# A four-layer graph network on one core: node rows gathered on 128 partitions and written as 112 + 13, a reordered preparation, and another division in the attention tail

**Profile.** One profiled execution on the slowest core, in us unless ns is written; L12 is line 12 of the kernel. 1 busy time (PEld: TensorE's weight loads), 2 busy tenths in 40 slices (PEclk: granted clock), 3 DMA queues, 4 the chain that ended last, 5 costly groups with the idle time before them and its releaser, 6 DMA issues.

```text
span 8139.4 us, 155997 instructions
## 1 busy us (share of the span) xinstructions
PE 6510.2 (80%) x55617; PEld 4630.6 (57%) x55617; DVE 6162.3 (76%) x10190; ACT 2986.0 (37%) x4164; POOL 5540.3 (68%) x5155
## 2 busy tenths in 40 slices
PE   0399699799979979997999688677758888888882
PEld 0266599677767767776777677566633333333330
DVE  4644288588968968886888466455559999999997
ACT  0265200388767867885886100000001111111110
POOL 1377577677667767776776577677767777777771
PEclk9999799799989989998999666678879999898995
DMA  3254222233333333333333122211114444444442
GB/s 136 62 161 152 76 71 73 64 108 110 101 87 113 109 86 106 107 106 85 107 106 102 49 54 52 43 31 30 29 46 158 180 161 174 167 166 175 160 181 103
DMA packets 367602, 852.05 MB, mean 105 GB/s; under 512 B 180755, under 2 KB 282663, under 8 KB 330445
## 3 DMA queue, kind: packets, MB, share of 16 engines
q1 hardware_dynamic: 200109, 733.50, 24.8%
q0 software_dynamic: 162864, 63.51, 6.2%
q10 hardware_dynamic: 4464, 52.82, 1.6%
HBM read 393.01 MB, written 456.18 MB: 104 GB/s over the span
## 4 chain that ended last, share of the span: by engine, by line
DVE 24%; issue 22%; POOL 19%; ACT 14%; PE 12%; DMA 7%; DVEq 1%; ACTq 1%; SPq 0%; POOLq 0%
POOL arena L703 16%; PE ps L1041 7%; ACT arena L792 5%; ACT arena L787 5%; DVE arena L1795 4%; DVE arena L1824 4%; ACT ps L860 4%; DMA arena<-pick_index 3%; PE ps L1083 3%; POOL arena L716 3%; DVE arena L1838 3%; DVE arena L1815 2%; ACT arena L855 1%; DVE arena L1626 1%; DMA arena<-dst_rows,arena 1%
## 5 line engine op out<-in xcount | busy, mean ns | idle before, releaser
L703 POOL DMA_INDIRECT arena<-table,index x2759 | 2722.2, 987 | 1124.4 <-issue 812.0
L1041 PEld LDWEIGHTS ps<-arena 128*128 128x128 bf16 x40920 | 2133.7, 103 | 337.2 <-issue 88.5
L1041 PE MATMUL ps<-arena 128*128 128x80 bf16 (+1 forms) x40920 | 2234.2, 216 | 113.1 <-DVE arena L1491 79.7
L1083 PE MATMUL ps<-kW3s,arena 128*128 128x256 f32 x6448 | 1815.4, 404 | 107.4 <-ACT ps L860 56.2
L735 POOL DMA_INDIRECT arena<-table,index x806 | 1411.2, 1751 | 283.7 <-issue 247.9
L1083 PEld LDWEIGHTS ps<-kW3s,arena 128*128 128x128 f32 x6448 | 1093.5, 189 | 430.6 <-ACT ps L860 184.8
L1626 DVE TENSOR_TENSOR arena<-ps,arena 128x512 f32<-128x512 f32 x1612 | 1095.3, 686 | 237.3 <-PE ps L1083 234.5
L703 POOL DMA_INDIRECT arena<-rel,index x961 | 1008.4, 1049 | 377.0 <-issue 279.0
L787 ACT ACTIVATE arena<-arena,neg_lanes 128x1280 bf16<-128x1280 f16 x620 | 837.5, 1352 | 1015.2 <-DMA arena<-pick_index 976.4
L1228 PE MATMUL ps<-arena 128*128 128x512 f32 x1612 | 855.4, 688 | 339.4 <-DVE arena L1784 285.6
L1633 DVE TENSOR_REDUCE arena<-arena 128x32 f32<-128x512 f32 x1612 | 1080.5, 677 | 0.0
(11 more groups left out here) (298 smaller groups left out, 5941.1 us busy)
## 6 DMA issues: line engine op xcount, KB each, us to landing
arena<-h_dram SPq DMA_DIRECT2D x124, 1664.0 KB
sum_rows<-arena SPq DMA_DIRECT2D x62, 3328.0 KB, 10.5
peak_rows<-arena SPq DMA_DIRECT2D x62, 1664.0 KB, 17.1
arena<-table,index POOLq DMA_INDIRECT x3565, 5.6
h_dram<-arena ACTq DMA_DIRECT2D x31, 1664.0 KB
arena<-pick_index SPq DMA_DIRECT2D x124, 320.0 KB
sums<-arena SPq DMA_DIRECT2D x186, 208.0 KB
sums<-arena SPq DMA_DIRECT2D x62, 416.0 KB
```

The source lines that it names most:

```text
L703: nc.gpsimd.indirect_dma_start(r[:, u * C:(u + 1) * C], None, tables[st], bass.IndirectOffsetOnAxis(index[:, s, u:u + 1], 0))\
L1041: mm = nc.tensor.matmul(to, hot[s][:, near, c * P:(c + 1) * P], part[:, near, :], start=(near == 0 and q == 0), stop=(near == NEAR - 1 and ...
L1083: m = nc.tensor.matmul(ps[:, b, j * CC:(j + 1) * CC], h2s[s][:, (2 * i + j) * P:(2 * i + j + 1) * P], kW3s[:, :], start=False, stop=(j == ...
```

**Timings so far.**

- time, median of 3 runs: 8150.31 us (8145.44 to 8150.56)
- profiled execution, its own time: 8141.28 us
- its span: 8139.4 us
- busy share: TensorE 80%, VectorE 76%, GpSimd 68%, ScalarE 37%
- chain that ended last: VectorE 24%, issue 22%, GpSimd 19%, ScalarE 14%, TensorE 12%, DMA 7%
- L703, edge gathers on 128 partitions: 2759, 987 ns each
- L735, gathers of the attention, 128 partitions: 806, 1751 ns each
- L716, node gathers on 125 partitions: 200, 1218 ns each
- rel_hot store, 128 partitions, 744 KB: 3.16 us on the chain

**Reference program.**

```python
edge_index = jnp.stack([src, dst])
x = _layernorm(x + _L0_gnn_ref(x, edge_index, ...))       # two graph convolutions, 16 -> 48 -> 32, and a dense layer
x = _layernorm(x + _L1_gnn_ref(x, edge_attr_6, ...))      # 4 x: msg = einsum('ei,eio->eo', nodes[src], w); mean over dst
x = _layernorm(x + _L2_gnn_ref(x, edge_type_8, ...))      # 2 x: mean per relation (8) and dst, times W[r]
x = _layernorm(x + _L3_gnn_ref(x, edge_attr_16, ...))

def _L3_gnn_ref(feat, efeat, W_msg, b_msg, W_attn, b_attn, src, dst):
    w_m = (efeat @ W_msg + b_msg).reshape(E, in_f, -1)
    w_a = (efeat @ W_attn + b_attn).reshape(E, in_f, -1)
    h_src = feat[src][:, :, None]
    e1 = w_m * h_src
    e2 = w_a * h_src
    seg_max = jax.ops.segment_max(e2, dst, num_segments=N)
    ex = jnp.exp(e2 - seg_max[dst])
    denom = jax.ops.segment_sum(ex, dst, num_segments=N)
    attn = ex / denom[dst]
    ft = jax.ops.segment_sum(e1 * attn, dst, num_segments=N)
    return ft.sum(axis=1)
```

**Modification.**

- Tiles that receive node rows have 128 partitions; the index of the last three is 0. A blank row is added behind each table of sums, and a node without an edge gathers that row, so the multiplications by `has` go.
- Writes of 125 node partitions are made as two, of 112 and of 13.
- The preparation is reordered: six loads are waited for first, four rows of the destination list are gathered ahead, the counts and weights of the relations are put between them, and ScalarE makes the split of the edge attributes and the copies into the relation table.
- The attention's first chunk waits for its gathers in three parts; the row of ones comes from a memset; the index load of every third chunk moves behind its feature load.
- In the tail the reciprocal becomes an exponential of a negated logarithm on ScalarE and one Newton step on VectorE, in five groups of other sizes; VectorE no longer waits for the last chunk's stores.

```diff
-NODE_GROUP = 5
+NODE_GROUPS = ((0, 6), (6, 12), (12, 18), (18, 22), (22, 25))
+FIRST_X = ((0, 4), (4, 8), (8, J3))
+ROW_RING = 4
+SPRAY = 112
+FIRST_LOADS = 6
...
-        agg = carve(NP, NT, 32)
+        agg = carve(P, NT, 32)
...
+        SPLIT = ((0, SPRAY), (SPRAY, NP))
+
+        def node_rows(sp, to, frm, done):
+
+            rows_ = to.rearrange("(p t) c -> p t c", t=NT)
+            for p0, p1 in SPLIT:
+                sp.dma_start(rows_[p0:p1], frm[p0:p1]).then_inc(done, 16)
...
-                        sp.dma_start(rel_v[:, t0:t1, :], ysb[:, t0:t1, 0:w]).then_inc(rel_written, 16)
+                        for p0, p1 in SPLIT:
+                            sp.dma_start(rel_v[p0:p1, t0:t1, :], ysb[p0:p1, t0:t1, 0:w]).then_inc(rel_written, 16)
...
-                if before:
+                if before and s:
                     sp.wait_ge(x_gathered[s], third_of(k) * (16 * J3))
                     sp.dma_start(index3[:, s, :], src3[:, k, :]).then_inc(index3_loaded[s], 16)
                 if before:
-                    sp.wait_ge(wa_ready, k * J3 - (R3 - 1) * J3)
-                sp.dma_start(efTs[s][0:17, :], ef3[:, k, :]).then_inc(ef_loaded[s], 16)
+                    sp.wait_ge(wa_ready if s else scored, k * J3 - (R3 - 1) * J3)
+                sp.dma_start(efTs[s][0:16, :], ef3[0:16, k, :]).then_inc(ef_loaded[s], 16)
+                if before and not s:
+                    sp.dma_start(index3[:, s, :], src3[:, k, :]).then_inc(index3_loaded[s], 16)
...
-                if t >= 2:
-                    pool.wait_ge(pre_pe2, t - 1)
-                nc.gpsimd.indirect_dma_start(edge_rows[t % 2][:, :], None, dst_rows,
+                if t >= ROW_RING:
+                    pool.wait_ge(pre_pe2, t - ROW_RING + 1)
+                nc.gpsimd.indirect_dma_start(edge_rows[t % ROW_RING][:, :], None, dst_rows,
...
+            for i in range(3):
+                if i:
+                    act.wait_ge(ea_less, i)
+                nc.scalar.activation(ea_p[i], ea_all, ACT.Copy).then_inc(ea_split, 1)
...
+            for g, (t0, t1) in enumerate(NODE_GROUPS):
+                act.wait_ge(node_gathered[g], 16 * (t1 - t0))
+                nc.scalar.activation(inverse[:, t0:t1, :], node_att[0:NP, t0:t1, 0:CC], ACT.Ln).then_inc(log_made, 1)
+                act.wait_ge(log_made, g + 1)
+                nc.scalar.activation(inverse[:, t0:t1, :], inverse[:, t0:t1, :], ACT.Exp, scale=-1.0).then_inc(inverse_made, 1)
...
+            for t in range(NT + 1):
+                dve.wait_ge(pre_gather[t % ROW_RING], 16 * (t // ROW_RING + 1))
...
+                if t < REL:
+                    count_relation(t)
...
+                if REL < t <= 2 * REL:
+                    weigh_relation(t - REL - 1)
...
-                step(v.tensor_tensor(a, a, over_t(has[:, :], C), ALU.mult))
...
             for s in range(R3):
-                dve.wait_ge(rows_stored[s], 32 * len(range(s, N3, R3)))
+                if s != LAST:
+                    dve.wait_ge(rows_stored[s], 32 * len(range(s, N3, R3)))
...
-                step(v.tensor_tensor(den, den, over_t(has[:, :], CC)[:, t0:t1, :], ALU.mult))
-                step(v.tensor_tensor(den, den, over_t(nohas, CC)[:, t0:t1, :], ALU.add))
-                step(v.reciprocal(den, den))
-                step(v.tensor_tensor(num, num, over_t(has[:, :], CC)[:, t0:t1, :], ALU.mult))
+                step(v.tensor_tensor(den, den, about, ALU.mult))
+                step(v.scalar_tensor_tensor(out=den, in0=den, scalar=-2.0, in1=about, op0=ALU.add, op1=ALU.mult))
                 step(v.tensor_tensor(num, num, den, ALU.mult))
```

More of the change, by code:

```diff
@@ L268, in build @@
         nextsame = carve(P, COLS)
-        shared = at[0]
         ea_all = carve(P, EDIM * COLS); ea_p = [carve(P, EDIM * COLS, dt=BF16) for _ in range(3)]
[L271 to L274, removed]
         after = at[0]
-        at[0] = after - 9 * COLS
+        at[0] = after - 3 * (EDIM * COLS // 2)
         rel_hot_sb = carve(P, NCH * RP, REL, dt=BF16)
-        assert at[0] <= after - COLS
+        assert at[0] <= after
         at[0] = after
@@ L287, in build @@
         node_row = carve(P, N + 1)
-        edge_rows = [carve(NP, COLS) for _ in range(2)]
+        edge_rows = [carve(P, COLS) for _ in range(ROW_RING)]
         hits = carve(NP, COLS); hits_n = carve(P, N + 1)
@@ L305, in build @@
         prevlast_row = carve(P, P); wholerow = carve(P, P)
+        relf = [ea_all[:, r * COLS:(r + 1) * COLS] for r in range(EDIM)] + [iota_n[:, r * COLS:(r + 1) * COLS].bitcast(F32) for r in range(2)]
+        relsum = [iota_n[:, 2 * COLS:3 * COLS].bitcast(F32)] + [hits_n[:, r * COLS:(r + 1) * COLS] for r in range(3)] \
+            + [dsti[:, :].bitcast(F32), typei[:, :].bitcast(F32), srcTi[:, :].bitcast(F32), idxf]
+        back = far
         at[0] = 0
@@ L327, in build @@
         ea_ = carve(P, CC); eb_ = carve(P, CC)
-        node_att = carve(NP, NT, 2 * CC)
-        nohas = carve(NP, NT)
+        node_att = carve(P, NT, 2 * CC)
         summed = carve(NP, NT, 16); summed2 = carve(NP, NT, 16)
+        at[0] = 0
+        inverse = carve(NP, NT, CC)
+        assert at[0] <= J3 * 2 * CC
         colfirst, collast, nextfirst, spanval, partno, ones1, spaneq, spanneg = (small[:, i:i + 1] for i in range(8))
@@ L373, in build @@
         h2_stored = [sem(f"h2_stored{s}") for s in range(2)]; h2_loaded = [sem(f"h2_loaded{s}") for s in range(2)]
-        pre_dma = sem("pre_dma"); pick_stored = sem("pick_stored"); pre_gather = [sem("pre_gather0"), sem("pre_gather1")]
-        ea_split = sem("ea_split"); ea_stored = [sem(f"ea_stored{i}") for i in range(3)]; kW1_split = sem("kW1_split"); kW1_laid = sem("kW1_laid")
+        pre_dma = sem("pre_dma"); pick_stored = sem("pick_stored"); pre_gather = [sem(f"pre_gather{s}") for s in range(ROW_RING)]
+        ea_split = sem("ea_split"); ea_less = sem("ea_less"); rel_found = sem("rel_found"); first_loaded = sem("first_loaded"); dst_stored = sem("dst_stored"); next_loaded = sem("next_loaded"); ea_stored = [sem(f"ea_stored{i}") for i in range(3)]; kW1_split = sem("kW1_split"); kW1_laid = sem("kW1_laid")
         nexti_cleared = sem("nexti_cleared"); kb3_split = sem("kb3_split"); dstf_made = sem("dstf_made")
@@ L391, in build @@
         rows_stored = [sem(f"rows_stored{s}") for s in range(R3)]
-        tail_pe = sem("tail_pe"); tail_dve = sem("tail_dve"); tail_act = sem("tail_act"); tail_dma = sem("tail_dma")
+        blank_made = sem("blank_made"); blank_stored = sem("blank_stored"); x_first = [sem(f"x_first{j}") for j in range(len(FIRST_X))]
+        log_made = sem("log_made"); inverse_made = sem("inverse_made"); tail_pe = sem("tail_pe"); tail_dve = sem("tail_dve"); tail_act = sem("tail_act"); tail_dma = sem("tail_dma")
         tail_gather = sem("tail_gather"); tail_scatter = sem("tail_scatter"); tail_ready = sem("tail_ready")
         shift_made = sem("shift_made"); own_cleared = sem("own_cleared"); fixed = sem("fixed")
-        node_gathered = [sem(f"node_gathered{g}") for g in range(NT // NODE_GROUP)]
+        node_gathered = [sem(f"node_gathered{g}") for g in range(len(NODE_GROUPS))]
         DENSE = [(16, [(W1s[:, :], 48, 2)]), (48, [(W2s[:, :], 32, 2)]), (32, [(Wfcs[:, :], 16, 2)])] \
@@ L467, in _ @@
         def _(sp):
-            for to, frm in LOADS:
+            for to, frm in LOADS[:FIRST_LOADS]:
+                sp.dma_start(to, frm).then_inc(first_loaded, 16)
+            for to, frm in LOADS[FIRST_LOADS:]:
                 sp.dma_start(to, frm).then_inc(loaded, 16)
+            sp.wait_ge(dstf_made, 1)
+            sp.dma_start(dst_rows, dstf[:, :]).then_inc(dst_stored, 16)
             sp.wait_ge(nexti_cleared, 1)
-            sp.dma_start(nexti[0:P - 1, :], ends[0:1, 1:P].rearrange("a p -> p a")).then_inc(pre_dma, 16)
+            sp.dma_start(nexti[0:P - 1, :], ends[0:1, 1:P].rearrange("a p -> p a")).then_inc(next_loaded, 16)
+            sp.wait_ge(blank_made, 1)
+            for to, n0, n1 in ((sum_rows, 0, 2 * CC), (sums16, CC, CC + 16), (sums32, CC, CC + 32)):
+                sp.dma_start(to[P * COLS:P * COLS + 1, :], blank[0:1, n0:n1]).then_inc(blank_stored, 16)
             sp.wait_ge(kb3_split, 1)
@@ L499, in _ @@
             sp.dma_start(pick_index.rearrange("(p j) -> p j", p=P), pick_f16).then_inc(pick_stored, 16)
-            sp.wait_ge(pre_dma, 16 * 9)
+            sp.wait_ge(pre_dma, 16 * 7)
+            sp.wait_ge(blank_stored, 48)
             sp.wait_ge(relhot_made, REL)
@@ L533, in _ @@
                     if C == 32:
-                        sp.dma_start(table16.rearrange("(p t) c -> p t c", t=NT), X[:, :, :]).then_inc(table_written, 16)
+                        node_rows(sp, table16, X[:, :, :], table_written)
                     else:
-                        sp.dma_start(table32.rearrange("(p t) c -> p t c", t=NT), feat[:, :, 0:32]).then_inc(table_written, 16)
+                        node_rows(sp, table32, feat[:, :, 0:32], table_written)
                 elif C == 32:
```

(166 more changed lines are left out.)

47 lines of the change are left out of this document (22 added, 25 removed).

**Estimate beforehand.** The prediction took the kernel, where the change acts, to be bound by short serial stretches around the long loops: preparation, node gathers, table writes and attention tail. Its terms summed to 286 us saved, so 7865 us, range 7775 to 7940.

**Effect.** Change in run time: -3.4%.

The changed kernel takes 7870.51 us (median of 4 runs, 7865.6 to 7874.11), against 8148.77 us for the kernel before on the same chip (8145.44 to 8150.56). The ratio is 0.966, with a 95% interval of 0.9645 to 0.9676: 278 us less. In the two profiled executions the spans are 8139.4 us and 7868.1 us, 271.3 us apart.

A forecast was written before the change was run, and what follows sets the result against it.

The forecast's parts named there:

- The preparation: Before the first edge gather: VectorE's 82.4 us wait overlapped, copies moved to ScalarE; end near 200 us, about 100 us saved.
- the two means that the forecast named: In the preparation: relation counting and weighing (some 80 us) put between the gathered rows, and four gathers kept in flight.
- The node gathers: Between stages: gathers on 128 partitions take 0.23 us less each, 25 gathers in eight stages, 46 us saved.
- The 5 us for the dropped multiplications: At the node gathers: 5 us saved by the multiplications that the change drops.
- The table writes: Between stages: nine writes at 5 us less each, 45 us saved; one write of 125 partitions takes 9.23 us.
- The 30 us for the relation tables: Writes of the relation tables, made like the node tables': 30 us saved, not priced by a row.
- The attention: Attention loop and tail: starting after four gathers gives about 10 us, the tail about 50 us.
- The tail: After the attention loop: a wait goes and reciprocals give way to two VectorE passes, about 50 us saved in all.
- the wait of 9.28 us: In the attention tail: this wait was to go entirely, as part of about 50 us saved.
- the five reciprocals: In the attention tail: five of 8.16 us give way to two passes of about 2 us on VectorE.
- ScalarE work ahead: In the attention tail: ScalarE was to work ahead of VectorE's two passes, within the about 50 us saved.
- The way to end slower: Attention loop: every third chunk's index load waits behind the feature load; 15 us lost in 21 chunks, 315 us; slower 0.02.

**Why the prediction was right, and where its terms were off.**

**The outcome.** The forecast was 7865 us, from terms that add up to 286 us; the kernel took 7870.51 us. The main cause is the preparation: the first edge gather starts at 202.47 us instead of 323.04 us, 120.6 us of the 271 us by which the spans differ. After it come the attention tail with 56.4 us, the node gathers with 51.3 us and the relation tables with 27.1 us. That the sum came within 6 us is in part luck: the node tables' writes were priced some 35 us too high, and the preparation (by 15 us), the tail (by 6 us) and the node gathers (by 5 us) too low.

**The preparation: right in kind, too small, and with two reasons too few.** The forecast was 100 us, from overlapping VectorE's wait of 82.4 us with other work and from moving copies to ScalarE. The first table's write starts at 191.87 us instead of 306.99 us, 115 us sooner. From the rows: the wait for the gathered rows went from 82.4 to 1.8 us (80.6 us); the copies of 13.32 us into the relation table and three of about 2.7 us on the edge attributes went to ScalarE (21.4 us, by which VectorE's busy time up to that write falls, from 191.1 to 169.7 us); the wait for the loads went from 20.2 to 9.9 us (10.3 us); a wait of 3.5 us for the store of the relation table went. The write itself is 5.3 us shorter, which the forecast had among the table writes. No run put the copies or the early loads back; their shares are read from the rows alone.

The early loads were not in the forecast. Nor was the shorter landing of the rows: with the relations put after the counts the first edge gather started 12.1 us later, with two gathers in flight instead of four 10.6 us later, and with both undone 35.0 us later, VectorE then waiting 35.5 us. The other 47 us of the old wait stayed away although the two means that the forecast named were undone. The traces divide them: VectorE's wait for the first two rows fell from 10.4 to 0.1 us, as they are gathered early, and that for the other 24 from 72.0 to 35.4 us, with a row landing in 3.6 us instead of 6.7 us. That the 128 partitions alone make these rows land sooner is argued and not shown, as no run put these gathers back on 125; for the tail's gathers, where one did, the landing went from 3.7 to 4.5 us.

**The node gathers: right.** The forecast took 0.23 us from each of 200 gathers, 46 us. A gather fell from 1209 to 944 ns, and with the node gathers alone put back on 125 partitions it took 1196 ns again and the 25 of a stage 36 us instead of 30 us. That is the number of partitions, and not the blank row or the index tile, which stayed. At the end of a stage the chain runs through these gathers, so nearly all of it reaches the end: 51.3 us. The 5 us for the dropped multiplications were right as well: eight of 0.58 or 0.99 us, 5.4 us in all.

**The table writes: the step that failed.** The forecast took 5 us from each of nine writes, 45 us, priced from the first one (9.23 us). That one did fall, to 3.98 us, and so did the second convolution's, from 9.25 to 4.67 us. But the other node tables aren't waited for last. Before the edge-network stages GpSimd's first edge gather starts only about 2 us sooner after the last node gather (8.1 us instead of 10.3 us, 0.6 us of it by the dropped multiplication), and the stage's last edge gather comes at the same distance as before (671.6 us instead of 672.2 us in the second of them): the chain there runs through TensorE's dense products and first picks, and these picks start 22.8 us after the last node gather instead of 23.7 us. With all writes made by 125 partitions again these stages moved by at most 1.4 us against another run on that chip, and the kernel took 35 us more than the changed kernel's ratio gives there, 25.2 us of it at the relation tables: about 10 us are left for the node tables, where 45 us were forecast. (By the gathers' start times they cost that run 5.5 us at the first table and 8 us at the five other starts outside the relations, of which the edge loops take up a part.) The 30 us for the relation tables, put in without a row, were nearly right: 27.1 us less wait, and 25.2 us of it back in that run.

**The attention: near in size, the tail in part by luck.** About 9 us came from the early start, 10 us were forecast. The tail gave 56.4 us where 50 us were forecast, but not by the forecast's terms. Its 50 us come out with the wait of 9.28 us and the five reciprocals at their full 40.8 us; the two passes that take their place, 15.0 us in the five groups, were not taken off, and the three dropped passes (two multiplications and an addition of 1.50 us in five groups, 22.5 us) were not counted. With VectorE's own reciprocal put back alone the tail took 102.4 us instead of 82.3 us: the division accounts for 20 us of the gain.

The wait of 9.28 us did not go either. The last chunk's store still stands on the chain with 9.27 us, and GpSimd's first gather of the tail now waits for it. What was gained is VectorE's work, which stood behind that store and now runs beside it: the first gather comes 10.1 us after the last sum instead of 20.0 us. Nor does ScalarE work ahead: VectorE waits 18.2 us before its first group, where it waited 16.3 us for the gathers alone, and for the third group the gathers, the logarithm, the loading of ScalarE's table (1.28 us) and the exponential stand on the chain. The dropped passes and the gather's earlier start make 32 of the 36 us that the division doesn't account for; the rest is faster node gathers and a shorter write of the output.

**The way to end slower did not come about.** The attention's loop with the later index load keeps its pace: from the first chunk's start to the last one's it takes 1919.2 us after and 1919.3 us before. GpSimd has the slack for it: in the loop it still waits 198.6 us for the index and for VectorE when it paces its gathers (218.0 us before).

**What to carry to other kernels.**

Count the partitions of every transfer: tiles of 125 rows were slow to gather and slow to write here, and padding the gather to 128 or cutting the write into 112 and 13 mended it. Price a shorter transfer only where it is the wait that ends last; before the edge-network stages another engine's work stood behind it, and next to nothing was gained. Where two means hide the same wait, undo each alone and then both: here each alone looked worth 10 to 12 us, and together they were worth 35 us.

**What was not expected of the hardware.**

A write of the first relation table by 125 partitions runs on a share of 0.31 of the DMA engines, at 114 GB/s; the same table in pieces of 112 and 13 runs at 0.86 and 264 GB/s (part of an index load included in both). The Trainium skill, page "DMA: Bandwidth & Descriptors", section "Why a DMA increments its semaphore by 16 and not by 1", says that a transfer is spread over the largest number of engines up to 16 that divides its outermost dimension on both sides; by that rule 125 gives 5 and 112 gives 16, and the trace agrees (0.31 of 16 is 5.0, and mostly five packets of the table were under way at once, against most often 16). The share can't be read so for small packets: the first node table, written by 125 partitions in packets of 64 bytes, shows 0.46 (308 to 316 us).

An indirect gather of three more partitions takes GpSimd less time, 944 ns against 1209 ns, and its rows land sooner, 3.7 us against 4.5 us in the tail; for the destination rows it was 3.6 us against 6.7 us with two in flight, there beside other changes. Why GpSimd's own time falls stays open. The packets of its queue fall too, from 162864 to 155520 in the whole kernel, and are 159120 with the node gathers alone on 125 partitions again: 3600 / 225 = 16 packets more for each of those 225 gathers, which leaves 3744 / 26 = 144 for each of the 26 that fetch destination rows.
